# The last nine stores of keys and values, issued by the queue of the next block

## What was changed

The store of the last sequence's values and the eight stores of its keys (pairs 6 and 7) are no longer issued by SyncE and ScalarE at the end of `ffn_inputs`. `ffn_inputs` returns them as a list, and SyncE issues them as its first instructions in the grouped attention, before it waits for their completion and loads the weights. The tiles, the sizes and the semaphores of the stores are the same. ScalarE's pair 7 thereby goes over SyncE's queue too.

```diff
+        self.extra, self.spent, self.pending, self.stores = extra, spent, pending, stores
...
+            for out, src, sem in a.stores:
+                sp.dma_start(out, src).then_inc(sem, 16)
             for sem, value in a.pending:
                 sp.wait_ge(sem, value)
             for out, src in a.extra:
...
-        def store_keys(eng, two):
+        def key_stores(two):
             b, half = two // 2, two % 2
             to = scratch["k"][b].rearrange("(x e) p (f s) -> e f p x s", e=2, f=2)
+            return [(to[e, half][64 * o:64 * o + 64], k_part[two % K_SLOTS][64 * e:64 * e + 64, o].bitcast(F32).rearrange("p x u n -> p x (u n)"),
+                     k_stored[two % K_SLOTS]) for o in range(2) for e in range(2)]
+
+        def value_store(b):
+            rows = v_tok[V_SLOT[b]] if b == B - 1 else v_tok[V_SLOT[b]][:]
+            return scratch["v"][b].rearrange("g p j n -> p g (j n)"), rows.rearrange("p g j n -> p g (j n)"), v_stored[V_SLOT[b]]
+
+        def store_keys(eng, two):
             eng.wait_ge(k_lo_done, 2 * (two + 1))
-            for o in range(2):
-                for e in range(2):
-                    eng.dma_start(to[e, half][64 * o:64 * o + 64],
-                                  k_part[two % K_SLOTS][64 * e:64 * e + 64, o].bitcast(F32).rearrange("p x u n -> p x (u n)"))\
-                        .then_inc(k_stored[two % K_SLOTS], 16)
+            for out, src, sem in key_stores(two):
+                eng.dma_start(out, src).then_inc(sem, 16)
...
-                store_values(b)
-                store_keys(sp, 2 * b)
+                if b < B - 1:
+                    store_values(b)
+                    store_keys(sp, 2 * b)
...
-                    if g % 4 == 3:
+                    if g % 4 == 3 and g < TILES - 1:
                         store_keys(act, g // 2)
...
-        return [(v_stored[2], 16), (k_stored[0], 64 * 3), (k_stored[1], 64 * 3)]
+        return [value_store(B - 1), *key_stores(2 * B - 2), *key_stores(2 * B - 1)], \
+            [(v_stored[2], 16), (k_stored[0], 64 * 3), (k_stored[1], 64 * 3)]
...
-                pending = ffn_inputs(nc, Sems(nc, ctx, "fi"), hbm, x_res, x_saved, ident, exponent, w_hi, w_lo, room, ffn_scratch, grouped_tiles)
+                stores, pending = ffn_inputs(nc, Sems(nc, ctx, "fi"), hbm, x_res, x_saved, ident, exponent, w_hi, w_lo, room, ffn_scratch, grouped_tiles)
```

More of the change, by code:

```diff
@@ L503, with __init__ @@
 class Attention:
-    def __init__(self, name, scale, q_slots, width, q_passes, k_slots, s_passes, out_hi, out_lo, scratch, rope, extra, spent, pending=()):
+    def __init__(self, name, scale, q_slots, width, q_passes, k_slots, s_passes, out_hi, out_lo, scratch, rope, extra, spent, pending=(), stores=()):
         self.name, self.scale, self.q_slots, self.width = name, scale, q_slots, width
@@ L509, in __init__ @@
         self.out_hi, self.out_lo, self.scratch, self.rope = out_hi, out_lo, scratch, rope
-        self.extra, self.spent, self.pending = extra, spent, pending
+        self.extra, self.spent, self.pending, self.stores = extra, spent, pending, stores
 class AttentionInputs:
@@ L1123, in store_values @@
             def store_values(b):
+                out, src, sem = value_store(b)
                 sp.wait_ge(v_done, NT * (b + 1))
-                sp.dma_start(scratch["v"][b].rearrange("g p j n -> p g (j n)"),
-                             v_tok[V_SLOT[b]].rearrange("p g j n -> p g (j n)") if b == B - 1 else
-                             v_tok[V_SLOT[b]][:].rearrange("p g j n -> p g (j n)")).then_inc(v_stored[V_SLOT[b]], 16)
+                sp.dma_start(out, src).then_inc(sem, 16)
             for b in range(B):
@@ L2035, in build @@
                 grouped = Attention("ga", float(HD) ** -0.5, 4, HD, q_passes, 1, [(0, 0), (1, 0)],
-                                    *(t[:, 2:4, :].rearrange("p k (m n) -> p (k m) n", n=D) for t in (w_hi, w_lo)), views, hbm["rope_ffn"], w2_loads[:-1] + [wg_load], la.all, pending=pending)
+                                    *(t[:, 2:4, :].rearrange("p k (m n) -> p (k m) n", n=D) for t in (w_hi, w_lo)), views, hbm["rope_ffn"], w2_loads[:-1] + [wg_load], la.all, pending=pending, stores=stores)
                 attention(nc, ga, grouped, grouped_tiles, x_res, ident, mask)
```

## What the kernel has to compute

```python
def reference(...):                                   # x: 4 x 512 x 256
    x = x + latent_attention(_layernorm(x), ...)      # 32 heads
    x = x + _L0_ffn_ref(_layernorm(x), ...)

def _L0_ffn_ref(x, ln_w, ff_ln_w, wq, wk, wv, wo, ...):
    h = _rms(x, ln_w)
    q = (h @ wq).reshape(B, S, NHEADS, HEAD_DIM)
    k = (h @ wk).reshape(B, S, KVHEADS, HEAD_DIM)
    v = (h @ wv).reshape(B, S, KVHEADS, HEAD_DIM)
    q, k = _rope(q, k)
    ...
    attn = jax.nn.softmax(scores, -1)                 # causal
    o = jnp.einsum('bhqk,bkhd->bqhd', attn, v).reshape(B, S, NHEADS * HEAD_DIM)
    x = x + o @ wo
    ...                                               # 4 of 16 experts for each token
```

## Where the time went without the edit

| | before |
|---|---|
| time, median of 3 runs | 2229.97 us (2229.25 to 2230.0) |
| the profiled execution: time, span | 2227.16 us, 2225.4 us |
| mean granted TensorE clock | 0.953 |
| PE busy | 2010.4 us (90%) |
| DVE busy | 1465.6 us (66%) |
| ACT busy | 1233.0 us (55%) |
| POOL busy | 1008.9 us (45%) |
| stretch 955 to 1080 us (`ffn_inputs`): PE busy, DMA share, GB/s | 95.37 us, 0.52, 167 |
| stretch 1116 to 1500 us (inside the attention): PE busy, DMA share, GB/s | 371.11 us, 0.08, 23 |

### Profiler output for the unedited kernel

One profiled execution on the slowest core, in us unless ns is written; L12 is line 12 of the kernel. 1 busy time (PEld: TensorE's weight loads), 2 busy tenths in 40 slices (PEclk: granted clock), 3 DMA queues, 4 the chain that ended last, 5 costly groups with the idle time before them and its releaser, 6 DMA issues. The chain is left out here.

```text
span 2225.4 us, 47924 instructions
## 1 busy us (share of the span) xinstructions
PE 2010.4 (90%) x13206; PEld 1618.2 (73%) x13207; DVE 1465.6 (66%) x4548; ACT 1233.0 (55%) x3635; POOL 1008.9 (45%) x1526
## 2 busy tenths in 40 slices
PE   6869999999999999978699999999999997599992
PEld 4658887888888788856577777877778776466771
DVE  2856766676666676649577777777777776753335
ACT  3536666666666666644366666666666664133330
POOL 0224444444444444434365555555555552176661
PEclk9789999999999999998799999999999996599996
DMA  9340000000000000016700100100010005132225
GB/s 236 87 129 1 0 14 21 0 0 14 21 0 0 24 12 0 0 37 195 230 20 14 35 19 14 40 14 16 19 33 16 19 10 192 56 102 86 87 88 210
DMA packets 77783, 117.52 MB, mean 53 GB/s; under 512 B 13025, under 2 KB 57442, under 8 KB 77090
## 3 DMA queue, kind: packets, MB, share of 16 engines
q1 hardware_dynamic: 65794, 91.98, 13.5%
q0 software_dynamic: 7584, 20.72, 3.0%
q10 hardware_dynamic: 4352, 4.20, 0.6%
HBM read 78.73 MB, written 38.14 MB: 53 GB/s over the span
## 5 line engine op out<-in xcount | busy, mean ns | idle before, releaser
L681 POOL TENSOR_SCALAR la_probs<-la_probs,la_inverse 128x512 f32<-128x512 f32 (+3 forms) x512 | 264.4, 537 | 406.9 <-DVE la_inverse L982 406.9
L681 POOL TENSOR_SCALAR ga_probs<-ga_probs,ga_inverse 128x512 f32<-128x512 f32 (+3 forms) x512 | 264.6, 538 | 255.0 <-DVE ga_inverse L982 252.9
L974 DVE CUSTOM_DVE_ANT_0 la_probs<-la_ps_s,mask 128x512 f32<-128x512 f32 (+3 forms) x512 | 240.4, 489 | 200.1 <-PE la_ps_s L746 187.0
L974 DVE CUSTOM_DVE_ANT_0 ga_probs<-ga_ps_s,mask 128x512 f32<-128x512 f32 (+3 forms) x512 | 235.6, 483 | 150.8 <-PE ga_ps_s L746 149.6
L877 ACT ACTIVATE ga_probs<-ga_probs,ga_neg_max 128x512 f32<-128x512 f32 (+3 forms) x512 | 285.0, 557 | 60.9 <-DVE ga_neg_max L974 60.8
L877 ACT ACTIVATE la_probs<-la_probs,la_neg_max 128x512 f32<-128x512 f32 (+3 forms) x512 | 285.9, 559 | 28.8 <-DVE la_neg_max L974 28.8
L746 PE MATMUL la_ps_s<-la_keys,la_qt_hi 128*128 128x512 f32 (+3 forms) x1024 | 257.9, 339 | 6.3 <-DMA la_keys<-scratch_lk 4.7
L761 PE MATMUL ga_ps_t<-ident,ga_probs 128*128 128x128 f32 x1280 | 206.1, 276 | 1.5 <-POOL ga_probs L681 0.5
L761 PE MATMUL la_ps_t<-ident,la_probs 128*128 128x128 f32 x1280 | 202.8, 273 | 1.7 <-POOL la_probs L681 0.8
L668 POOL TENSOR_TENSOR ga_q_tok<-ga_rot_a,ga_rot_b 128x512 f32<-128x512 f32 x128 | 164.0, 1281 | 86.3 <-DVE ga_rot_b L957 84.8
L746 PE MATMUL ga_ps_s<-ga_keys,ga_qt_hi 128*128 128x512 f32 (+3 forms) x512 | 178.8, 362 | 15.7 <-DVE ga_neg_max L974 15.6
(11 more groups left out here) (318 smaller groups left out, 5195.1 us busy)
## 6 DMA issues: line engine op xcount, KB each, us to landing
ga_keys<-scratch_fk SPq DMA_DIRECT2D x32, 256.0 KB, 2.6
w_lo<-in_L_ffn_w SPq DMA_DIRECT2D x8, 1024.0 KB, 11.1
w_lo<-scratch_expert_rows SPq DMA_DIRECT2D x3, 2048.0 KB, 12.3
lw_raw_o<-in_L_attn_o_w SPq DMA_DIRECT2D x8, 512.0 KB, 11.2
x_res<-in_L_attn_hidden_states SPq DMA_DIRECT2D x2, 2048.0 KB, 22.5
ga_values<-scratch_fv SPq DMA_DIRECT2D x32, 128.0 KB, 2.0
lw_raw_q<-in_L_attn_q_b_w SPq DMA_DIRECT2D x8, 384.0 KB, 5.6
lw_raw_q<-in_L_attn_q_b_w SPq DMA_DIRECT2D x16, 192.0 KB, 6.3
```

What stands on the lines that cost most here:

```text
L681: last = nc.gpsimd.tensor_scalar(pr, pr, inverse[k % P_RING][:, c:c + 1], 1.0, ALU.mult, ALU.mult)
L974: nc.vector.tensor_tensor_reduce(out=probs[k % P_RING][:, P_OFF[q]:P_OFF[q] + nk], in0=ps_s[(3 * k + n) % 2][:, col:col + nk], in1=mask[:, ...
```

## On the chip

About level: a run takes 0.24% less time than it did.

| | before | after |
|---|---|---|
| time, median of 20 runs | 2229.66 us (2222.19 to 2232.36) | 2224.68 us (2213.2 to 2232.21) |
| ratio, 95% interval | | 0.9976 (0.9965 to 0.9987) |
| the profiled execution: time, span | 2227.16 us, 2225.4 us | 2217.34 us, 2215.6 us |
| mean granted TensorE clock | 0.953 | 0.954 |

By this ratio the change makes the kernel faster by 0.24%, 5.4 us of 2229.66, with an interval of 2.9 to 7.8 us; the two medians differ by 5.0 us. Single executions lie up to 10 us apart before the change and up to 19 us after it.

A forecast was written before the change was run, and what follows sets the result against it. DMA issue, not computation, was taken to bound the end of the block preparing the attention's inputs. 2229.97 - 5.65 = 2224.3, plus 0.3 for landing wait and code loading, gave 2224.6 us, range 2222.8 to 2227.0.

The forecast's parts named there:

- SyncE's issues alone would have held the block as well: End of the input block: the SP queue's four issues, 1076.94 to 1082.69, would alone hold the block until 1082.69.
- about 12 us of issue there and 6 us of landing: Start of the attention: nine stores on SP, landed by about 1098, weight loads issued until about 1102; nothing reaches TensorE.
- The 0.3 us for a landing wait and for loading code: Block's end: 0.3 us added to 2224.3 for the landing wait and for code that engines load while they wait.
- up to 1.0 us from ScalarE's earlier key stores: Block's end: SyncE awaits key stores issued before 1075, there between 1078.3 and 1080.5; at worst takes back 1.0 us.
- the prediction's 0.71 us: Block's end to attention: first matmul 0.71 us after the subtraction ends at 1079.51, so at about 1080.2.
- The rival, TensorE's clock: Attention's start: clock still rises at 1093, next block starts late; some 6 us given back, 2230 or 2235; slower 0.03.

## Review

### Why the prediction was right

The prediction was 2224.6 us, in a range of 2222.8 to 2227.0; measured were 2224.68 us. That the mechanism held is shown below; that the number agrees to 0.1 us is luck, as the measured gain has an interval of 2.9 to 7.8 us.

**The main cause.** Before the change the next block's first matmul waited for the last four issues of key stores on ScalarE's queue: computation had ended at 1079.51 us, the issues ran from 1079.54 to 1085.19, and the matmul came at 1085.90. After the change the matmul came 0.66 us after the last subtraction instead of 6.39 us. The gap fell by 5.73 us in the traces, and the time by 5.4 us (0.24%, interval 0.13 to 0.35%). The traces of six kernels that differ in where these stores are issued show that the end of the block follows the last issue in it, on whichever queue it is, and without such an issue the last computation and an earlier store's landing:

| stores issued at the block's end | last issue ends after the subtraction | gap from the subtraction to the first matmul | matmul after the last issue |
|---|---|---|---|
| before: 5 SyncE, 4 ScalarE | 5.68 us (ScalarE) | 6.39 us | 0.71 us |
| 5 SyncE | 4.57 us (SyncE) | 5.26 us | 0.69 us |
| 4 ScalarE | 3.25 us (ScalarE) | 3.95 us | 0.70 us |
| 9 SyncE | 7.26 us (SyncE) | 7.95 us | 0.69 us |
| none: the whole change | | 0.66 us | |
| none: the stores left out altogether | | 0.58 us | |

**Both queues had to be emptied.** The prediction said that SyncE's issues alone would have held the block as well, to 3.2 us after the subtraction. With only ScalarE's stores moved the block was held for 4.57 us, 1.4 us longer than said, so this move alone brought 6.39 - 5.26 = 1.1 us; with only SyncE's moved it was 2.4 us. Together they bring 5.73 us, more than the sum of 3.6 us, since each queue hides behind the other. ScalarE's four issues are also slower while SyncE's stores are in flight (5.65 us, 3.21 us without them).

**Behind the end of the block the stores cost nothing that shows.** The prediction put about 12 us of issue there and 6 us of landing, and had SyncE's queue free 9 us before the first key reload (1102 and 1111). Measured in the kernel after: 9.7 us of issue (1077.07 to 1086.77), the weight loads issued from 1089.54 to 1093.95, the reload at 1107.28, 30.16 us after the first matmul (30.76 us before). The queue was free 13 us before it was needed, better than said. This stretch depends on the clock too, so kernels in which the clock rose alike are to be compared: with nine stores behind the end of the block it took 30.16 us, with four 30.16 us, and with five 30.12 us. With a late rise it took 31.14 us with the stores left out altogether and 31.36 us with all nine issued in the block before. From the first matmul to the next block's first activation the six kernels take 769.4 to 771.0 us: 769.7 us with all nine stores behind the end, 770.5 us without them. A cost of more than about 1 us would show in these traces; the weight loads move with the stores, so their share was not separated.

**The 0.3 us for a landing wait and for loading code.** The prediction feared up to 1.0 us from ScalarE's earlier key stores, for whose landing SyncE still waits in the block. It counted the 5.5 us to landing from the end of their issue (1075), where the profile counts from its start (1073.27 for the last one, which by that would have landed at 1078.8, ahead of the subtraction's end). In the kernel after the time to landing was 7.1 us and not 5.5, and the landing did come last, 0.2 us behind the subtraction; with the stores left out it came 0.1 us behind it. In both traces the first matmul came 0.45 us after that landing, which accounts for the gaps of 0.66 and 0.58 us. They are still no longer than the 0.69 to 0.71 us that follow a last issue, so against the prediction's 0.71 us neither the landing nor the loading of code costs anything, but the landing is what holds the end of the block now, and a later one would lengthen the gap.

**The rival, TensorE's clock, went the other way.** The prediction feared that the clock would rise no earlier than before, with matmuls at the lower clock for some 6 us more. The granted clock rose 3.3 us after the attention's first matmul in the kernel after, and 3.5 and 3.4 us with only ScalarE's four or only SyncE's five stores moved; it rose after 7.1 us before the change, after 9.2 us with the stores left out and after 9.5 us with all nine in the block (each worked out from the granted clock of windows of 3 or 4 us). The stretch to the key reload follows it: 30.1 to 30.2 us with the early rise, 30.76 us before, and 31.14 and 31.36 us with the two latest. So the whole of this effect is about 1.2 us, less than the 5.7 us that would be needed to undo the gain; between the two traces before and after it is 0.6 us in favour of the change. What sets the rise stays open. The gap alone doesn't: the kernel without the stores has nearly the same short gap as the kernel after (0.58 and 0.66 us) and the late rise. But the early rise came in just the three kernels in which SyncE begins the attention with stores, and the late one in the three in which it doesn't, while TensorE was busy for 2.98 to 3.03 us of the first 4 us in all six. With one trace of each kernel these rows can't tell an effect of the stores from chance, so this part of the outcome can't be claimed as foreseen. The Trainium skill, "TensorE: Matmul & The Clock Gate", Part 1, says that the number of cold matmuls (those at the lower clock) of one kernel varies from run to run. The rises from 3.3 to 9.5 us in these traces are compatible with that; they don't show it, as there is one trace of each kernel.

**How sure.** The ratio's whole interval lies below 1, so the kernel is faster; a gain of 0.2% lies within it, so whether the gain is larger than that is not shown. The gap comes from one trace of each kernel. The ratios of the experiments, with intervals of 0.3 to 0.4%, hold what the gaps say and could not have ranked the kernels alone: with only ScalarE's stores moved the ratio says 4 us (-0.2 to 8.5) where the gap says 1.1 us.

### What to carry to other kernels

Where blocks end with all engines joining, as here, a DMA issue after the last computation can be on the critical path, even on a queue with no computation to do; if the data isn't read at once and its buffer stays untouched, issue it as the first thing of the next block, on a queue that is idle there. Look at all queues at that point: moving the one that ends last gives only the distance to the next. Then look at which landing the block still waits for: here one that came 0.2 us after the last computation. And look for the gain in the gap itself: here it was 5.73 us, in executions that differ by up to 19 us.

### What the runs showed of the hardware

The time to issue one 256 KB store (256 rows of 1 KB) depends on what is already in flight. With no other transfer in flight ScalarE's four took 3.21 us (0.60 us for the quickest, median 0.73 us); with SyncE's stores in flight the same four took 5.65 us (0.60 us for the quickest, median 1.57 us), with the DMA share of that stretch at 1.01. Four on SyncE behind 1 MB of values and ScalarE's earlier stores took 6.67 us. So issue is no fixed cost of the instruction here; that it waits for room behind transfers would fit, and was not tested. A second queue brought little here: the eight key stores were issued within 8.25 us by two queues (1076.94 to 1085.19, ScalarE's from 1079.54 on) and within 9.27 and 9.82 us by one.

The Trainium skill, "DMA: Bandwidth & Descriptors", section "Issuing engines are not separate DMA queues", says that the DMAs of all issuing engines run on the same 16 DMA engines and that a second one saves only time of issue, "which is usually small relative to the DMA itself". These traces agree with the first: in the kernel before, from 1079.5 to 1085.2 us, SyncE's queue (q1) takes 72.7% of the 16 engines and ScalarE's (q10) 28.8%. As for the second, one issue took 1.57 us (median) where one store lands 5.5 us after its issue begins, and four issues in a row took 5.65 us, so here the time of issue was not small.

```profile
q1 hardware_dynamic: 1173, 1.13, 72.7%
q10 hardware_dynamic: 522, 0.51, 28.8%
scratch_fk<-w ACTq DMA_DIRECT2D x4, 256.0 KB, 5.5
```

Much of the spread of executions arises in the first 136 us: the same instructions reach the first rotated queries of the first attention between 128.5 and 135.7 us in the traces of six kernels that differ only later. From that row to the end, less the gap at the block's end, the six take 2083.2 to 2086.8 us, a spread of 3.6 us against the 7.2 us up to it. What causes the difference stays open.
